# The diagonal steps' row sums: from TensorE's ones matmuls to VectorE adds

## What was changed

In each block, the steps that GpSimd leaves are still those after a fixed step. Of those on the diagonal, the first becomes a target, and VectorE adds every later one into it, over the later one's tiles: one step in the blocks of 4 steps, two in those of 8, three in those of 12 and 16 (in the last unit, where GpSimd adds one step less in each block, 2, 3, 3 and 3). The add of a step stands at the head of the next step's order on VectorE and waits for the weighting of its step and for the add before it. TensorE's sums run over what is left, after the last add. Since the sums have fewer columns, the function that spreads the maxima over the steps gets other weights. In the experts, ScalarE's write into `ye` waits for the store of three tiles ago, no more for that of two tiles ago.

```diff
+            def folded_into(b):
+                apart = [g for g in range(block_start(b) + 1, block_start(b + 1)) if g not in ADDED_BY]
+                return [g for g in apart if not full(g) and first_tile(g) >= 0][0]
+
+            def folds_of(b):
+                return list(range(folded_into(b) + 1, block_start(b + 1)))
...
             def summed_apart(b):
-                return [g for g in range(block_start(b) + 1, block_start(b + 1)) if g not in ADDED_BY]
+                return [g for g in range(block_start(b) + 1, block_start(b + 1))
+                        if g not in ADDED_BY and g not in FOLD_STEP]
...
-                out_ = gap[0] + next_[0:1] + gap[1] + next_[1:2] + gap[2] + next_[2:3] + [("weigh", g)]
+                ready = [("fold", d) for d in (g - 1,) if d in FOLD_STEP]
+                out_ = ready + gap[0] + next_[0:1] + gap[1] + next_[1:2] + gap[2] + next_[2:3] + [("weigh", g)]
...
+                    out_.append(("fold", g))
                     out_.append(("sums", block_of(g)))
...
+                def fold(g):
+                    b = block_of(g)
+                    into, t0 = folded_into(b), first_tile(g)
+                    dve.wait_ge(pv_done, g + 1)
+                    wait(dve, folded, FOLD_STEP[g] - 1)
+                    whole = probs_of(into)[:, t0:HG]
+                    dve.tensor_tensor(whole, whole, probs_of(g)[:, t0:HG], ALU.add).then_inc(folded, 1)
...
+                    pe.wait_ge(folded, FOLD_STEP[folds_of(b)[-1]])
                     if total_first:
                         total()
...
-                        if not (isinstance(t, int) and t < 2):
-                            act.wait_ge(y_stored, 16 * (t - 1))
+                        if not (isinstance(t, int) and t < 3):
+                            act.wait_ge(y_stored, 16 * (t - 2))
```

More of the change, by code:

```diff
@@ L880, in layer_kernel @@
             sc_done, exp_done, pv_done, added = sem("sc_done"), sem("exp_done"), sem("pv_done"), sem("added")
+            folded = sem("folded")
             sums_read, inv_step = sem("sums_read"), sem("inv_step")
@@ L964, in probs_of @@
                 return prob_sum[:, block_of(g) % 2]
+            def folded_into(b):
[3 more added lines that the diff above has]
+                return list(range(folded_into(b) + 1, block_start(b + 1)))
+            FOLD_STEP, folds = {}, 0
+            for b in range(len(BLOCKS)):
+                for g in folds_of(b):
+                    folds += 1
+                    FOLD_STEP[g] = folds
             def adds_of(b):
@@ L1325, in attention_vector @@
                             piece(a)
+                        elif what == "fold":
+                            fold(a)
                         elif what == "sums":
@@ L1443, in attention_tensor @@
                             weigh(a)
-                        else:
+                        elif what == "sums":
                             if a == len(BLOCKS) - 1:
```

## The computation

```python
xn = _layernorm(x)
# attention
scores = einsum('bqkgd,bskd->bkgqs', Qg, K) / sqrt(32)
scores = where(causal, -inf, scores)
attn = softmax(scores)
out = einsum('bkgqs,bskd->bqkgd', attn, V).reshape(Bx, Tx, C)
attention = out @ Wo + bo
# experts
g = silu(einsum('td,edh->teh', x, w_gate)) * einsum('td,edh->teh', x, w_up)
routed = einsum('teh,ehd,te->td', g, w_down, comb)
shared = silu(x @ sw_gate) * (x @ sw_up) @ sw_down
x = x + attention + routed + shared
```

## The kernel as it stood

| What | Time |
|---|---|
| TensorE busy over the span | 2122.8 us (96%) |
| VectorE busy over the span | 1474.3 us (67%) |
| ScalarE busy over the span | 1207.1 us (55%) |
| GpSimd busy over the span | 1214.3 us (55%) |
| TensorE's weight loads for `p_prep` (L1350) waiting for VectorE's maxima (L1264), 620 to 1780 us | 32.4 us in 44 waits |
| ScalarE's `ye` (L1625) waiting for the store of an earlier tile, 1800 to 2110 us | 0.7 us in 1 wait |

### One profiled run, no edit

One profiled execution on the slowest core, in us unless ns is written; L12 is line 12 of the kernel. 1 busy time (PEld: TensorE's weight loads), 2 busy tenths in 40 slices (PEclk: granted clock), 3 DMA queues, 4 the chain that ended last, 5 costly groups with the idle time before them and its releaser, 6 DMA issues.

```text
span 2202.9 us, 35613 instructions
## 1 busy us (share of the span) xinstructions
PE 2122.8 (96%) x11772; PEld 1464.6 (66%) x11772; DVE 1474.3 (67%) x2788; ACT 1207.1 (55%) x2149; POOL 1214.3 (55%) x519
## 2 busy tenths in 40 slices
PE   6999999998899999999999999999989999999999
PEld 5787777776445455555545455454458999999977
DVE  5333333335786777767776677776459999999954
ACT  4222222222255465655655566566669999999941
POOL 3122111112277798997988899899844444444410
PEclk9999999999799999999999999999999999999999
DMA  7322332341500202011030011001047644444477
GB/s 231 120 96 91 101 110 82 120 126 51 111 20 21 59 21 54 20 40 40 21 73 21 20 40 40 11 6 45 13 154 194 149 82 79 76 77 80 76 241 237
DMA packets 106582, 178.79 MB, mean 81 GB/s; under 512 B 22592, under 2 KB 32832, under 8 KB 106080
## 3 DMA queue, kind: packets, MB, share of 16 engines
q1 hardware_dynamic: 83408, 130.61, 20.4%
q0 software_dynamic: 18448, 38.24, 9.6%
q10 hardware_dynamic: 4608, 8.39, 1.0%
HBM read 104.95 MB, written 71.70 MB: 80 GB/s over the span
## 4 chain that ended last, share of the span: by engine, by line
PE 61%; DVE 6%; POOL 3%; DMA 2%; SPq 1%; issue 1%; ACT 1%; ACTq 0%; DVEq 0%; POOLq 0%
PE p_sc L1374 12%; PE p_o L1398 11%; PE p_prep L1350 10%; PE p_yr L1701 6%; PE p_ur L1690 6%; PE p_gr L1690 6%; PE p_a L1785 4%; DVE chunk_max L1264 2%; PE p_prep L1424 2%; POOL prob_sum L1185 2%; SPq L1131 1%; PE p_prep L1415 1%; DVE masked_scores L1267 1%; DVE masked_scores L1274 1%; DMA y_scratch<-ye,slot_token_and_weight 1%
## 5 line engine op out<-in xcount | busy, mean ns | idle before, releaser
L1185 POOL TENSOR_TENSOR prob_sum<-prob_sum,probs 128x2048 f32<-128x2048 f32 (+1 forms) x172 | 782.5, 4549 | 164.1 <-ACT probs L1231 125.1
L1231 ACT ACTIVATE probs<-p_sc 128x512 f32<-128x512 f32 x960 | 521.9, 601 | 354.2 <-PE p_sc L1374 240.5
L1264 DVE TENSOR_REDUCE chunk_max<-p_prep 128x1 f32<-128x1024 f32 x256 | 303.0, 1216 | 79.8 <-PE p_prep L1350 79.4
L1267 DVE CUSTOM_DVE_ANT_0 masked_scores<-p_prep,masked_tail 128x640 f32<-128x640 f32 (+3 forms) x256 | 252.5, 1019 | 89.4 <-PE p_prep L1350 89.3
L1550 POOL DMA_INDIRECT y_scratch<-ye,slot_token_and_weight x71 | 129.8, 1828 | 250.8 <-ACT ye L1625 250.8
L1398 PE MATMUL p_o<-probs,v_all 128*32 128x512 f32 (+3 forms) x2304 | 266.8, 535 | 0.1
L1635 DVE TENSOR_TENSOR gu_lr<-weights,gu_hr 128x704 fp32r<-128x704 f32 x284 | 240.6, 888 | 6.8 <-ACT gu_hr L1580 4.4
L1374 PE MATMUL p_sc<-q_rest,k_early 98*128 98x512 f32 x524 | 213.0, 439 | 4.1 <-DMA q_rest<-max_T 4.1
L373 POOL TENSOR_TENSOR hT_l<-hf,hT_h 128x512 fp32r<-128x512 f32 x40 | 51.9, 1296 | 296.7 <-ACT hT_h L434 296.7
L1580 ACT ACTIVATE gu_hr<-weights 128x704 fp32r x284 | 208.8, 787 | 8.3 <-PE p_ur L1690 5.7
L1350 PE MATMUL p_prep<-k_early,q_rest 96*128 96x512 f32 (+2 forms) x608 | 189.1, 398 | 19.0 <-DVE chunk_max L1264 12.0
(11 more groups left out here) (220 smaller groups left out, 4143.7 us busy)
## 6 DMA issues: line engine op xcount, KB each, us to landing
q_rest<-q_columns_scratch SPq DMA_DIRECT2D x84, 256.0 KB, 4.5
q_columns_scratch<-qT_h SPq DMA_DIRECT2D x32, 256.0 KB, 2.0
q_columns_scratch<-qT_l SPq DMA_DIRECT2D x32, 256.0 KB, 2.1
xr<-in_L_attn_x SPq DMA_DIRECT2D x32, 256.0 KB, 2.9
xn_scratch<-xn SPq DMA_DIRECT2D x8, 1024.0 KB, 5.4
y_scratch<-y_sb SPq DMA_DIRECT2D x32, 256.0 KB, 2.0
attention_scratch<-o_sb SPq DMA_DIRECT2D x32, 256.0 KB, 5.0
y_in<-y_scratch SPq DMA_DIRECT2D x32, 256.0 KB, 4.1
```

The lines of the kernel that those rows point to most:

```text
L1185: pool.tensor_tensor(total, total, probs_of(g)[:, t0:HG], ALU.add).then_inc(added, 1)
L1231: act.activation(probs_of(g)[:, qt], p_sc[:, n % SC_BANKS], ACT.Exp, scale=SCALE).then_inc(exp_done, 1)
L1264: dve.tensor_reduce(chunk_max[:, b % 2, at:at + 1], bank, AX.X, ALU.max).then_inc(x_read, 1)
L1267: dve.tensor_tensor_reduce(out=masked_scores[:, n % 2, 0:cols], in0=bank[:, 0:cols], in1=mask[:, 2 * QB - cols:2 * QB], scale=1.0, scalar= ...
```

## On the chip

New time over old: 1.0654, so slower.

The kernel with the change took 2352.27 us (median of 4 runs, 2351.23 to 2355.21) against 2209.28 us for the kernel before (median of 4 runs): a ratio of 1.0654, 95% interval 1.0635 to 1.0672, so 143 us slower. The profiled execution's span is 2353.5 us.

What follows compares the result with a forecast made beforehand. TensorE was taken to set attention's pace, busy 135 to 136 us of each 140. Saving 28, less 10 and 3 for stalls and 5 for GpSimd, plus 1 for the relaxed wait, left 11 us: 2198 us, range 2184 to 2212.

Steps and rivals of the forecast that it cites:

- The price of VectorE's adds: In attention, VectorE's adds of 1536, 1024 and 512 elements take 1.80, 1.24 and 0.68 us, about 10 us a unit.
- The stall by the adds' own length: In attention, TensorE's preparation banks wait for maxima behind the adds: 0.6 us a long block, about 10 us, others 3 us.
- The strongest way to the other side: VectorE's adds delay maxima by their length less 1 us: each long block loses 2.5 us, gains 1.29; kernel about 2222 us.
- The saving: In attention, TensorE drops the ones matmuls of the folded steps: 3.4 us a unit, 4.5 in the last, 28 us in all.
- The share that was to be lost to a wait for GpSimd's total: In sixteen-step blocks, part of the 1.29 us saved turns into a wait for GpSimd, some 5 us over the units.
- The relaxed wait: In the experts, ScalarE's relaxed wait for a store gains at most 1 us, as it waited 0.7 us once.

## Looking back

### Why the prediction was wrong

It forecast 2198 us, 11 us faster; the kernel took 2352, 143 us slower. The main cause is that VectorE's new adds waited for GpSimd's adds: they took 196 us in all where their own work is some 82, and TensorE, held up behind them, stood idle and lost clock. With each add turned into a copy with one input, at the same place and with the same waits, the kernel took 2219 us.

- **The price of VectorE's adds failed, and that is the main cause.** The step read: the adds of 1536, 1024 and 512 elements take 1.80, 1.24 and 0.68 us, from VectorE's subtractions of 704 and 512 elements. Those subtractions ran in the experts, from 1622 us on, and GpSimd's last add of a step into its running sum had ended at 1606. In attention GpSimd is in such an add about three quarters of the time (783 of 1059 us before), and an add of VectorE with two inputs from SBUF that meets GpSimd's running add of 4.6 us waits until that has ended: the adds took 3.64, 4.29 and 0.85 us on average, 196 us together. With the add turned into a copy with one input they took 82 us and the kernel 2219 us; with the adds cut to 32 elements they still took 131 us and the kernel 2300 us; with GpSimd's adds cut to 32 elements instead, the full adds took 82 us and the kernel 2224. The own lengths (1.75, 1.22, 0.68 us) were priced well; the wait was missing. The Trainium skill, page "SBUF — State Buffer", sections "SBUF: two separate sides" and "Who interferes with whom", states it: a VectorE instruction with two SBUF inputs contends with a GpSimd instruction that reads SBUF, whoever comes first holds the shared ports for the whole instruction, and the other fully blocks. The trace agrees: a VectorE add of 1024 elements that started 0.3 us after a GpSimd add of 4.57 us ended 1.10 us behind it.
- **TensorE's clock was not in the sum.** Because VectorE's maxima come behind the new adds in its order, TensorE stood idle 155 us of attention instead of 40. Behind these gaps the granted clock fell to 0.50, in the stretch read for over 8 us, and the mean in attention went from 0.98 to 0.89. TensorE's matmuls other than the shortened sums took 60 us more, beside 115 us more of idle time.
- **The stall by the adds' own length was priced about right, the clock behind it at nothing.** The prediction took 0.6 us for each block of 12 or 16 steps, 13 us with the other blocks. With the one-input copies TensorE's idle time rose by 14 us over attention, but its other matmuls took 32 us more at a mean clock of 0.94, more than the 25 us that the shorter sums saved. The strongest way to the other side, 2222 us from adds that delay the maxima by nearly their whole length, lies beside the 2219 and 2224 us measured with the wait for GpSimd away, but by chance: by its sum the blocks of 12 and 16 steps would lose some 40 us to stalls, and the idle time rose by 14.
- **The saving was real.** 28 us were forecast for the ones matmuls of the diagonal steps; the ones matmuls of the steps that GpSimd leaves fell from 66.6 to 43.8 us with the change, at the lower clock, and to 41.7 with the one-input copies. The share that was to be lost to a wait for GpSimd's total (5 us) did not show: no wait of TensorE for GpSimd is among those of attention after the change.
- **The relaxed wait was mis-sized.** The term for ScalarE's wait in the experts, which the change relaxed to the store of three tiles ago, was at most 1 us, from a wait of 0.7 us read in a part of that stage. Over the whole stage ScalarE waited 9.2 us in 7 waits, near its start and at its end, and this wait relaxed alone made the kernel 6.5 us faster (2201.5 us, ratio 0.9975, interval 0.9964 to 0.9986).

### What to carry to other kernels

Before an elementwise operation with two SBUF inputs goes to VectorE, look at what GpSimd runs at that moment: beside an add of GpSimd its price was here the rest of that add plus its own length, even for 32 elements, and everything behind it in VectorE's order waited too. Take the price of an instruction from a stretch where the other engines do what they will do beside it. And where a change puts gaps into a stretch in which TensorE has been busy almost without pause, price the matmuls behind each gap also at half the clock.

### What the runs showed of the hardware that was not expected

- A VectorE add of 32 elements took 0.15 us alone and 4.33 us beside a GpSimd add; the record shows the wait as busy time of VectorE, so no row of waits in attention names GpSimd as what VectorE waited for. The sign is a duration that does not follow the size: 4288 ns on average for 1024 elements and 3644 ns for 1536.
- VectorE's maxima with one input in PSUM and a mask in SBUF kept their length beside GpSimd's full adds: 1220 ns for 1024 elements in the kernel before, and 1221 ns with GpSimd's adds cut to 32 elements. So did a copy with one input in SBUF: 1212 ns for 1024 elements beside full adds of GpSimd.
- Within 8 us in which TensorE was busy 1.75 us, its granted clock fell from 1.00 to 0.50, and it stayed there for over 4 us of gapless work. With the one-input copies it fell from 1.00 to 0.50 too, within 8 us in which TensorE was busy 5.86 us and no gap was longer than 1.28 us.
